# Four stage starts of a convolution network: order of constants, loads and one store, and the last sums of a scan

**Trace summary.** How to read it: one execution, slowest core, us unless ns; L and a number is a source line. 1 busy time by engine, 2 the same in 40 slices (tenths; PEclk the granted TensorE clock), 3 DMA queues, 4 the chain that set the end, 5 groups by cost and what they waited for, 6 DMA issues and landing times. The chain is left out here.

```text
span 12668.1 us, 315986 instructions
## 1 busy us (share of the span) xinstructions
PE 12261.6 (97%) x126170; PEld 8490.2 (67%) x126170; DVE 7918.5 (63%) x17482; ACT 5434.7 (43%) x11157; POOL 4647.2 (37%) x3557
## 2 busy tenths in 40 slices
PE   7999999899999999899999999999998999999999
PEld 6877444477767777555555555555556888888887
DVE  0000577533334544588888888888886777777777
ACT  0000111211123333455555555555555777777777
POOL 0000222100000045566666666666663444444444
PEclk9999999999999999899999999999998999999999
DMA  4333455783765489666666666666662222222222
GB/s 128 134 132 132 129 156 156 160 158 67 157 120 154 146 202 232 105 87 89 89 88 87 88 89 88 88 88 88 88 88 66 56 56 56 56 56 56 56 56 53
DMA packets 2310008, 1323.93 MB, mean 105 GB/s; under 512 B 1872228, under 2 KB 2219867, under 8 KB 2222959
## 3 DMA queue, kind: packets, MB, share of 16 engines
q1 hardware_dynamic: 2041484, 1201.47, 48.0%
q10 hardware_dynamic: 267232, 104.65, 3.5%
HBM read 648.72 MB, written 450.74 MB: 87 GB/s over the span
## 5 line engine op out<-in xcount | busy, mean ns | idle before, releaser
L1583 PE MATMUL l_m<-l_wa,l_pix 128*128 128x288 f32 x8192 | 2211.3, 413 | 13.5 <-DMA l_left<-k_rim_dram 13.5
L1583 PEld LDWEIGHTS l_m<-l_wa,l_pix 128*128 128x128 f32 x8192 | 1475.4, 190 | 699.5 <-issue 376.1
L1439 POOL TENSOR_TENSOR l_qkv<-l_qkv,l_copies 128x576 f32<-128x576 f32 x1024 | 1436.8, 1403 | 635.1 <-DVE l_qkv L1775 635.1
L1429 POOL TENSOR_TENSOR l_pix<-l_raw 128x516 f32<-128x516 f32 x1024 | 1216.0, 1188 | 1041.9 <-DVE l_t L1812 1017.3
L1285 PE MATMUL l1h_ps<-l1h_ring,l1h_w 96*96 96x256 f32 x6120 | 1326.7, 379 | 50.8 <-ACT l1h_ring L1233 47.2
L1056 PE MATMUL l1v_ps<-l1v_rows,l1v_w 96*96 96x256 f32 x6120 | 1326.4, 378 | 31.2 <-ACT l1v_rows L1029 31.2
L1285 PEld LDWEIGHTS l1h_ps<-l1h_ring,l1h_w 96*96 96x96 f32 x6120 | 998.7, 163 | 378.8 <-issue 47.5
L1269 POOL TENSOR_TENSOR l1h_columns<-l1h_blocks,l1h_ring 96x2048 f32<-96x2048 f32 x64 | 355.9, 5579 | 2418.8 <-DVE l1h_ring L1318 2418.8
L1056 PEld LDWEIGHTS l1v_ps<-l1v_rows,l1v_w 96*96 96x96 f32 x6120 | 990.7, 162 | 366.6 <-issue 30.3
L2093 PEld LDWEIGHTS l_e<-k_ident,l_turn 128*112 128x112 f32 x9900 | 1070.1, 133 | 173.3 <-issue 111.2
L2093 PE MATMUL l_e<-k_ident,l_turn 128*112 128x128 f32 x9900 | 1158.5, 275 | 12.4 <-ACT l_turn L2176 4.3
(11 more groups left out here) (245 smaller groups left out, 21184.4 us busy)
## 6 DMA issues: line engine op xcount, KB each, us to landing
l0a_x<-x_px_dram SPq DMA_DIRECT2D x128, 1176.0 KB, 5.2
l0b_x<-x_in_dram SPq DMA_DIRECT2D x128, 493.8 KB
l_raw<-l_raw SPq DMA_DIRECT2D x128, 483.6 KB, 7.2
l_raw<-x_dram SPq DMA_DIRECT2D x1280, 48.0 KB, 3.7
l_x<-x3p_dram SPq DMA_DIRECT2D x132, 384.0 KB
l_out<-x_dram SPq DMA_DIRECT2D x528, 96.0 KB
out_dram<-l_out SPq DMA_DIRECT2D x132, 384.0 KB
x_dram<-l0b_out ACTq DMA_DIRECT2D x256, 193.5 KB, 3.1
```

The source lines that it names most:

```text
L1429: nc.gpsimd.tensor_tensor(pix[:, n % 2, i, half * HALF:(half + 1) * HALF].rearrange("p (r w) -> p r w", w=PW), in0, in1, op).then_inc(pix_ ...
L1439: nc.gpsimd.tensor_tensor(q, q, copies[:, g % 2, 1:2, :].broadcast_to([128, 2, OUTC]), ALU.add)\
L1583: last = nc.tensor.matmul(bank[i][:, 0:OUTC], pix[:, k, i, first:first + 128], wa[:, b, i, :], start=True, stop=(i in (1, 2)))
```

**Starting point.**

- time, median of 3 runs: 12674.14 us
- profiled execution, its own time: 12669.85 us
- its span: 12668.1 us
- PE busy: 12261.6 us (97%)
- DVE busy: 7918.5 us (63%)
- ACT busy: 5434.7 us (43%)
- POOL busy: 4647.2 us (37%)
- mean granted clock of TensorE: 0.984

**Computes.**

```python
# x: (4, 48, 256, 256) float32
x = x + L0(_gn(x))   # 1x1 conv, depthwise 3x3, channel attention, projection
x = x + L1(_gn(x))   # four recurrent scans: down, up, right, left
x = x + L2(_gn(x))   # 1x1 conv to 288, depthwise 3x3, q*k by FFT of 8x8 patches, norm, v*, projection
x = x + L3(_gn(x))   # 1x1 conv, FFT mask of 8x8 patches, depthwise 3x3, gelu gate, projection

def _gn(v, G=16, eps=1e-5):
    g = v.reshape(B_, G, C_ // G, H_, W_)
    m = jnp.mean(g, axis=(2, 3, 4), keepdims=True)
    s = jnp.var(g, axis=(2, 3, 4), keepdims=True)
    return ((g - m) / jnp.sqrt(s + eps)).reshape(v.shape)
```

**Patch.** The setup stage no longer stores the filter; its buffer lives on through the attention stage, which issues the store behind its first four block loads. In that stage PE waits for the taps' two constants alone before the tap products. At the end of the horizontal scan VectorE makes the last addition of the second half and the four plain sums of the last block; ScalarE keeps the squares. In layer 2 three constants go first and the others behind block 0's loads, ScalarE issues block 1's loads, the shift of block 1 moves behind `copy_left(0)`, the clearing of `left` is gone, and the filter products alternate between two pairs of PSUM banks. Layer 3 loads the filter behind its first x, in three parts, each when the one before has landed.

```diff
@@ stage_setup
-        d = sb("d", [128, C3, PPOS])
+        d = S["d"]
...
-            sp.dma_start(D["l3d"], d[:]).then_inc(stored, 16)
-            sp.wait_ge(stored, 48)
+            sp.wait_ge(stored, 32)
@@ stage_l0_attention
+            sp.dma_start(first[:], D["l0_first"]).then_inc(taps_in, 16)
+            sp.dma_start(others[:], D["l0_others"]).then_inc(taps_in, 16)
...
                 for dst, src in cs[3 * k:3 * k + 3]:
                     sp.dma_start(dst[:], D[src]).then_inc(consts, 16)
+            sp.dma_start(D["l3d"], S["d"][:]).then_inc(S["d_stored"], 16)
...
+            sp.wait_ge(S["d_stored"], 16)
...
-            pe.wait_ge(consts, 16 * 11)
+            pe.wait_ge(taps_in, 32)
             for c in range(CHUNKS):
...
             pe.wait_ge(cleared, 2)
+            pe.wait_ge(consts, 16 * 9)
@@ stage_l1_horizontal
                     for t, square in enumerate((ACT.Copy, ACT.Square)):
-                        if t or i or c < WBLK - 1:
+                        if c == 0 and t == 0:
+                            continue
+                        if c == 0:
+                            act.wait_ge(counted, 2 * B * (WBLK - 1) + i)
+                        elif t or i or c < WBLK - 1:
...
+                    if k == 0 and g == 1:
+                        continue
                     pool.wait_ge(state[g], left_step(k * BATCH))
...
-            dve.wait_ge(counted, 2 * B * WBLK)
+            dve.wait_ge(z_loaded[0], 64 * (WBLK // 2))
+            dve.wait_ge(state[1], STEPS)
+            images = slice(GI, B)
+            nc.vector.tensor_tensor(in_block(Y, left_slot(0), images)[:, :, :, 0:BATCH],
+                                    in_block(Z, 0, images)[:, :, :, 0:BATCH], batch(1, 0), ALU.add).then_inc(added[1], 1)
+            for i in range(B):
+                dve.wait_ge(added[i // GI], 2 * WBLK)
+                last = nc.vector.tensor_reduce(sums[:, 0, i, 0:1], Y[:, left_slot(0), i], AX.X, ALU.add)
+            last.then_inc(summed, 1)
+            dve.wait_ge(summed, 1)
+            dve.wait_ge(counted, 2 * B * (WBLK - 1) + B)
@@ stage_l2
+            for dst, src in ((e1, "k_e1i"), (e2, "k_e2i"), (win, "l2_w")):
+                sp.dma_start(dst[:], D[src]).then_inc(hidden_in, 16)
+
+            def other_consts():
+                for dst, src in cs:
+                    sp.dma_start(dst[:], D[src]).then_inc(consts, 16)
+                sp.dma_start(wout[:, 0, :], D["l2_wout"]).then_inc(consts, 16)
...
-            for n in range(2):
-                load(n)
-            for n in range(2):
-                shift_columns(n)
+            load(0)
+            other_consts()
+            shift_columns(0)
             copy_left(0)
+            shift_columns(1)
             load(2)
...
-                if b > 0:
-                    pe.wait_ge(w_ready, b)
-                nc.tensor.matmul(m0[:, 0:OUTC], lb[:, b, 0:128], win[:], start=True, stop=True)
-                nc.tensor.matmul(m1[:, 0:OUTC], lb[:, b, 128:256], win[:], start=True, stop=True).then_inc(w_psum, 1)
+                if b > 1:
+                    pe.wait_ge(w_ready, b - 1)
+                nc.tensor.matmul((m0, m2)[b % 2][:, 0:OUTC], lb[:, b, 0:128], win[:], start=True, stop=True)
+                nc.tensor.matmul((m1, m3)[b % 2][:, 0:OUTC], lb[:, b, 128:256], win[:], start=True, stop=True)\
+                    .then_inc(w_psum, 1)
...
             act.wait_ge(cleared, 1)
+            load_block(act, 1)
...
-            nc.vector.memset(left[:], 0.0)
...
-            dve.wait_ge(consts, 16 * 13)
+            dve.wait_ge(hidden_in, 48)
...
             last.then_inc(lb_ready, 1)
+            dve.wait_ge(consts, 16 * 10)
@@ stage_l3
-            sp.dma_start(d[:], D["l3d"]).then_inc(consts, 16)
...
             load_x(0, 0, 0, True)
+            for j in range(3):
+                if j > 0:
+                    sp.wait_ge(d_in[j - 1], 16)
+                sp.dma_start(d[:, j * C:(j + 1) * C, :], D["l3d"][:, j * C:(j + 1) * C, :]).then_inc(d_in[j], 16)
...
-            pe.wait_ge(consts, 48)
+            pe.wait_ge(consts, 32)
...
                 for j in range(3):
+                    if first:
+                        pe.wait_ge(d_in[j], 16)
                     convolve(n, j)
```

More of the change, by code:

```diff
@@ L458, in stage_l0_attention @@
         consts, cleared, w_done, w_out, w_ready = (sem(n) for n in ("consts", "cleared", "w_done", "w_out", "w_ready"))
+        taps_in = sem("taps_in")
         loaded = [sem(f"loaded{k}") for k in range(BUF)]
@@ L475, in _ @@
         def _(sp):
-            cs = ((first, "l0_first"), (others, "l0_others"), (diag, "k_diag"), (sel, "k_sel0"), (e1, "k_e1a"), (e2, "k_e2a"),
-                  (wqk, "l0_wqk"), (proj, "l0_proj"), (temp, "l0_temp"), (xc, "x_cols"), (xk, "x_corners"))
-            assert len(cs) == 11
+            cs = ((diag, "k_diag"), (sel, "k_sel0"), (e1, "k_e1a"), (e2, "k_e2a"), (wqk, "l0_wqk"), (proj, "l0_proj"),
+                  (temp, "l0_temp"), (xc, "x_cols"), (xk, "x_corners"))
+            assert len(cs) == 9
+            sp.dma_start(first[:], D["l0_first"]).then_inc(taps_in, 16)
+            sp.dma_start(others[:], D["l0_others"]).then_inc(taps_in, 16)
             def load(at, k):
@@ L656, in _ @@
             dve.wait_ge(w_ready, 1)
-            dve.wait_ge(consts, 16 * 11)
+            dve.wait_ge(consts, 16 * 9)
             gn = S["gn"]
@@ L1107, in stage_l1_horizontal @@
         unused = ctx.enter_context(nc.psum_tensor("l1h_unused", [128, V * WB], F32))
-        sums, counted = sb("sums", [C2, 2, B, WBLK]), sem("counted")
+        sums, counted, summed = sb("sums", [C2, 2, B, WBLK]), sem("counted"), sem("summed")
         norm = {n: sb(n, shape) for n, shape in (("sel", [128, 128]), ("mom", [C2, 2, B]), ("ch", [128, 2, B]),
@@ L1387, in stage_l2 @@
             sem(n) for n in ("consts", "cleared", "zeroed", "lb_ready", "w_psum", "w_ready"))
+        hidden_in = sem("hidden_in")
         scaled, masked, counting, mixed, halved = (sem(n) for n in ("scaled", "masked", "counting", "mixed", "halved"))
@@ L1413, in there, with load_block @@
             return lag <= p < TOTAL + lag
+        def load_block(eng, n):
+            b, blk, k = n // NBLK, n % NBLK, n % NR
+            tile = raw[HI:HI + C, k, :].rearrange("p (r w) -> p r w", w=PW)[:, :, 0:W]
+            for s, first in ((1, 0), (0, 1)):
+                src = D["x2"][b:b + 1, :, s, :, bass.ds(blk * RP + first, RP + 1), :]
+                for v in range(RP + 1):
+                    eng.dma_start(tile[:, 2 * v + 1 - s, :].rearrange("p (n x) -> p n x", x=WB),
+                                  src.rearrange("a n c v x -> (a c) n v x")[:, :, v, :]).then_inc(loaded[k], 16)
         @block.gpsimd
@@ L1466, in _ @@
         def _(sp):
-            cs = ((win, "l2_w"), (dwa, "l2_dwa"), (dwb, "l2_dwb"), (sign, "k_sign"), (bdw, "l2_bdw"), (e1, "k_e1i"), (e2, "k_e2i"),
+            cs = ((dwa, "l2_dwa"), (dwb, "l2_dwb"), (sign, "k_sign"), (bdw, "l2_bdw"),
                   (a, "k_a"), (cinv, "k_c"), (gb, "l2_gb"), (bout, "l2_bout"), (norm["sel"], "k_sel3"))
[L1469 to L1472, removed]
+            assert len(cs) == 9
+            for dst, src in ((e1, "k_e1i"), (e2, "k_e2i"), (win, "l2_w")):
[4 more added lines that the diff above has]
+                sp.dma_start(wout[:, 0, :], D["l2_wout"]).then_inc(consts, 16)
             sp.wait_ge(cleared, 1)
-            sp.wait_ge(zeroed, 2)
             for k in range(2):
@@ L1479, in load @@
             def load(n):
-                b, blk, k = n // NBLK, n % NBLK, n % NR
                 if n >= NR:
@@ L1485, in load @@
                     sp.wait_ge(left_in[(n - NR) % 2], 128 + 128 * ((n - NR) // 2))
[L1486 to L1491, removed]
+                load_block(sp, n)
             def shift_columns(n):
                 k = n % NR
+                if n < 2:
+                    sp.wait_ge(zeroed, 2)
                 sp.wait_ge(loaded[k], 160 + 160 * (n // NR))
@@ L1760, in _ @@
                 for i, factor in enumerate((dwa[:, 0, :], ga[:, 1, :], ga[:, 2, :], dwa[:, 2, :])):
-                    nc.vector.tensor_tensor(wa[:, b, i, :], m0[:, 0:OUTC], factor, ALU.mult)
-                nc.vector.tensor_tensor(wb[:, b, :], m1[:, 0:OUTC], gl[:], ALU.mult).then_inc(masked, 1)
+                    nc.vector.tensor_tensor(wa[:, b, i, :], (m0, m2)[b % 2][:, 0:OUTC], factor, ALU.mult)
+                nc.vector.tensor_tensor(wb[:, b, :], (m1, m3)[b % 2][:, 0:OUTC], gl[:], ALU.mult).then_inc(masked, 1)
                 dve.wait_ge(masked, b + 1)
@@ L1929, in stage_l3 @@
         consts, prep, wy_done, wy_out, cleared = (sem(n) for n in ("consts", "prep", "wy_done", "wy_out", "cleared"))
+        d_in = [sem(f"d_in{j}") for j in range(3)]
         x_loaded, res_loaded, stored = sem("x_loaded"), sem("res_loaded"), sem("stored")
@@ L2188, in gelu @@
                 nc.scalar.activation(band_piece(n, j, piece), one_half(0, piece), ACT.Gelu).then_inc(gelu_out, 1)
```

(9 more changed lines are left out.)

**Outcome.** About level: a run takes 0.42% less time than it did.

| | before | after |
|---|---|---|
| time, median | 12674.03 us (12665.86 to 12681.83, 6 runs) | 12620.74 us (12617.87 to 12623.98, 6 runs) |
| ratio | | 0.9958, 95% interval 0.9946 to 0.9971 |
| span of the profiled execution | 12668.1 us | 12615.0 us |
| PE busy | 12261.6 us | 12268.2 us |

The change saves 53 us. PE runs the same 126170 matmuls and is busy 6.6 us longer; what went is time in which it stood, 59.7 us of it. It compares two single executions: over the eight profiled kernels of this document the last stretch alone lies between 3016.0 and 3031.0 us, so that this sum also equals the difference of the medians is in part chance.

A forecast was written before the change was run, and what follows sets the result against it. PE was busy 97% of the span, so time could be had only where a stage begins and PE stands still. The terms 18 + 15 + 7 + 14.5 + 17.5 = 72 us took 12674 to 12602 us, range 12588 to 12624.

The forecast's parts named there:

- The store off the path: Setup to attention: the next stage no longer waits for the 7.4 MB filter's store to land; some 18 us less.
- it would not stall the loads of later blocks: Attention stage: the store shares queues with loads from the fifth block on, asked for some 17 us ahead; no stall expected.
- The tap products run under the block loads: Attention start: taps' two constants first, main work about 15 us in instead of about 31; 15 us less.
- The filter's load behind the first x: Layer 3's start: PE waits about 3.5 us for two small constants, not 21 for the whole filter; 17.5 us less.
- At the end of the scan: End of horizontal scan: GpSimd's second addition goes to VectorE, ScalarE's eight passes become four beside four reductions; 7 us less.
- Layer 2's start: Layer 2's first main matmul: about 27.5 us after the stage's start instead of 42; 14.5 us less.
- The rival: Whole kernel: less idling costs PE's clock one per cent, 123 us back, 12725 us; slower by over 0.2% given 0.03.
- the two terms of the attention stage: Setup to attention: 18 us for the store no longer waited for, 15 us for the taps' constants first.

**Why the prediction was right in direction and 19 us too high in gain.**

The main cause of the measured 53 us is that PE no longer waits for two moves of the 7.4 MB filter and for one order of constants. With the store alone moved behind the first block loads the kernel took 12648.16 us where the one before took 12665.59 (17.4 us less); with the filter's load alone moved behind layer 3's first x, in parts, 12650.59 us (15.0 less by the medians, 18.7 by the start of the stage); with the taps' constants alone first, 12654.74 where the one before took 12672.28 (17.5 less by the medians, 13.8 by the start). By the medians the three add up to 50 us, by the stretches of the changed kernel in which they act to 51.0, of the 53. The scan's end and layer 2's start gave 3.4 us each.

The measured 12620.74 us lies inside the forecast range, 12588 to 12624 us, by 3.3 us. The width of the range, which no step of the forecast works out, took up two missed steps; the steps of the sum fared as follows.

- The store off the path was forecast at 18 us: 18.4 measured. That it would not stall the loads of later blocks held: with the store alone moved, PE was busy 103.75 of the 104 us behind the start of its main work.
- The tap products run under the block loads, forecast at 15 us: 13.7. The main work waited, as said, for the constants that are queued behind three of the four block loads; it began 16.8 us after the stage's start and not 15.
- The filter's load behind the first x, forecast at 17.5 us: 18.9. PE's first matmuls waited 2.4 us for the two small constants and not 3.5. That the filter's parts land before the first convolution, 18 us later, held for the first part alone: the third was issued 2.9 us behind that convolution's start. Yet no convolution waited, as each needs its own part only.
- At the end of the scan VectorE takes over GpSimd's last addition and ScalarE's four plain sums, forecast at 7 us: 3.4. The four reductions (2.2 us each) and the four squares were as reckoned. What was wrong is VectorE's addition, reckoned at 2.2 us beside GpSimd's, so that it got no term of its own: it took 7.9 us there, and 3.8 us when it was made to wait for GpSimd's end. So the reductions began 3.6 us after the first half was ready. The Trainium skill, GPSIMD Engine Reference, section Specifications, says that the SBUF interfaces are shared with VectorE, with contention for VectorE's instructions that have two SBUF inputs; the trace agrees: this addition reads two SBUF tensors, and 4.2 us beside GpSimd's addition took hardly anything off its 3.8.
- Layer 2's start, forecast at 14.5 us: 3.4. This step failed, and it is 11 of the 19 us. It had ScalarE's queue take 7 us of block loads off SyncE's, as if that queue had a rate of its own. The 20 loads took 13.9 us to issue on one queue before, and 13.9 us on two after (from 5143.10 to 5157.01 us): SyncE's ten took 12.8 us beside ScalarE's and 6.1 us without them, so the constants behind them landed 26.0 us after the stage's start, and the filter work of 12.8 us followed; a start at the forecast 27.5 us wanted them at about 14.7. With block 1's loads given back to SyncE, behind the constants, the filter work was over 28.1 us after the stage's start, near the forecast, and the first main matmul came at 33.6 us instead of 38.9, behind copies that SyncE issues after those loads. So the second queue cost 5.3 us of the 11; the other 6 are close to the 6.6 us that SyncE needs for block 1's issues, with the copies queued behind them; the forecast had counted these as gained. Layer 2's other edits (the shift of block 1 behind the left copies, `left` no longer cleared, filter products on two pairs of PSUM banks) were not run apart, so what each gives within the 3.4 us is not shown. The Trainium skill, DMA: Bandwidth & Descriptors, section Issuing engines are not separate DMA queues, says that DMAs of all issuing engines run on the same 16 DMA engines and that starting them on several engines saves only the sequencers' time. The trace agrees that nothing else is saved, but here the sequencer's time was not saved either (13.9 us both ways), and the measurement decides.
- The rival, that less idling would cost the clock one per cent overall, did not come: the mean granted clock was 0.986 after and 0.984 before, and PE was busy 6.6 us longer where that rival wanted 123. Behind the attention stage's pass over x the clock did fall, and that stretch grew by 7.7 us (last section); whether less idling is the reason is not shown.

The shortfall of 19 us is thus 11.1 at layer 2's start, 3.6 at the scan's end, 0.9 in the two terms of the attention stage, 1.6 net in that stage's pass and tail, 0.7 in setup, whose length differs by 3 us between executions, and 2.6 in layer 2's main part, less 1.8 gained at layer 3's start and elsewhere. The 2.6 us are not only scatter: that part took 4371.4 to 4372.3 us in the four profiled kernels with layer 2's old start and 4372.8 to 4374.3 us in the four with the new one. What in the new start costs it stays open.

**What to carry to other kernels.**

A large store or load whose data is not needed soon belongs behind the next stage's first small loads: two such moves gave 18.4 and 18.9 us here, each about the wait that stood in the timeline before. Constants that an engine needs first belong first in the queue: that gave 13.7 us. A second issuing queue was not a second rate here: when the transfers are many short runs, put what unblocks the other engines first in one queue, and check in the timeline how long the issues themselves take. An addition moved from GpSimd to VectorE did not overlap with GpSimd's own (7.9 us beside it, 3.8 alone), so reckon such a pair one after the other until a timeline shows otherwise.

**What the runs showed of the hardware that was not expected.**

Beside GpSimd's addition (5.5 us, unhurt), VectorE's took 7.87 us, of which 3.7 lie behind GpSimd's end; alone it took 3.82 us. That is still 1.7 times the 2.2 us of VectorE's reduction over as many elements: the operand in the ring is read in a strided order, and whether that is the reason was not tried.

While the block loads were issued, the share of the DMA engines' time stood above one (columns: length; busy time of PE, PEld, DVE, ACT, POOL; granted clock, DMA share, GB/s), in the kernel before on one queue and after on two:

```profile
5182.40:5196.40 14.00, 4.57 (x8) 2.33 (x8) 7.98 (x23) 0.00 (x0) 0.00 (x0) 0.50 1.22 82
```

```profile
5144.20:5157.00 12.80, 4.21 (x8) 2.50 (x8) 2.80 (x8) 0.00 (x0) 3.35 (x2) 0.50 1.65 79
```

About 80 GB/s move in both, so the second queue brought no bytes more per time. With the constants issued ahead of SyncE's block loads it was less: in the last 6.1 us of the 20 issues, when only SyncE still issued, 57 GB/s moved.

```profile
5161.50:5167.60 6.10, 1.49 (x3) 1.16 (x4) 5.90 (x18) 0.00 (x0) 0.00 (x0) 0.50 1.68 57
```

These loads are runs of 64 bytes (16 float32); whether it is the making of the descriptors or the engines that sets the rate can't be told apart by these runs.

The attention stage's last small matmuls ran at another clock in each kernel with the store moved. PE in the 20 to 28 us behind its pass over x, before and with the store alone moved:

```profile
1319.00:1339.00 20.00, 15.46 (x132) 0.83 0.01 1
```

```profile
1298.50:1326.00 27.50, 22.96 (x131) 0.58 0.00 1
```

The same work takes 15.5 us and 23.0 us busy; the granted clock in the second sits mostly at the lower level, 1.2 GHz, after gaps of PE that are the same in both (the longest 2.3 us). From the last matmul of the pass to the next stage it is 49.6 or 49.7 us in the three kernels with the store in its old place, and 57.3 to 58.2 us in the five with it moved. In four of these five the pass itself was 6.1 us shorter (1152.1 against 1158.2 us, granted clock 1.00 against 0.99 in most of its stretches), in the fifth 0.5 us. Why the clock falls there in some of these kernels stays open; no run isolates it.
